# x first in the load queue, latent products on row halves, and score banks given back in pairs: a four-layer transformer stack on eight Trainium2 cores

## The chip, the cores and the metric

The kernel runs on the eight cores of one Trainium2 chip. Each core takes two of the sixteen sequences (512 tokens of 256 features each) and all the weights; the cores don't exchange anything. The metric is the device time of the slowest core, in microseconds (us). The names of the engines: PE is TensorE (matrix products; its weight loads are shown as PEld), DVE is VectorE, ACT is ScalarE, POOL is GpSimd, and SP is SyncE, which issues most of the DMAs.

## The reference

Six layers, one after the other, each added to its input. Cut to what is computed:

```python
x = x + 0.5 * L0_ffn(layernorm(x))      # A: 3 cycles of a 4-layer network, which gives a coupling per token
x = x + L0_attn(layernorm(x))           # B: causal attention from latents, 16 heads, rope
x = x + 0.5 * L0_ffn(layernorm(x))      # C: as A
x = x + 0.5 * L1_ffn(layernorm(x))      # D: 64 small networks of 16 hidden units
x = x + L1_attn(layernorm(x), ...)      # E: strided attention, then a ReLU network (256-1024-256)
x = x + 0.5 * L1_ffn(layernorm(x))      # F: as D

# L0_ffn, per cycle:
tf = sigmoid(gelu(gelu(gelu(out @ w1 + b1) @ w2 + b2) @ w3 + b3) @ w4 + b4)
out = out + (0.1 + r * (0.7 * gf + 0.3 * tf - 0.5) * 2) * twist(out)   # gf: the same for a whole sequence
# L0_attn:
kv = x @ W_kv                            # 64 latents
kv = kv * rsqrt(mean(kv * kv) + eps) * g_kv
q_c = x @ W_q                            # 128 latents
k, v = [kv @ W_kdec | rope(x @ W_krope)], kv @ W_vdec
q = [q_c @ W_qdec | rope(q_c @ W_qrope)]
out = softmax(causal(q @ k.T) / sqrt(48)) @ v @ W_o
```

## The kernel before, in words

**Steps and orders.** The work is cut into steps such as `1:max.B.3.0`: sequence 1, operation `max`, stage B, group of four heads 3, round 0. Four tables written out by hand, `ORDER_PE`, `ORDER_DVE`, `ORDER_ACT` and `ORDER_POOL`, say in which order each engine does its part of the steps; nothing is reordered afterwards, and each engine waits on semaphores for what it needs. In `ORDER_PE` a step also names the bank of PSUM it writes, after `@`. PSUM has eight banks of 128 x 512 values, and `take` makes PE wait until the former job of the banks has been read. The two sequences are interleaved: while one is in attention (B), the other is in a network (A or C).

**Stage A (and C)**, per half of a sequence (256 tokens): `xt` transposes the normalized tokens, then three cycles of `h1`, `h2`, `h3`, `tf` (PE products, an ACT function after each) and `mix` (four DVE operations, lines 955 to 958), then `back` transposes again. `gc` is the small network of the whole sequence (128x1 products). `stats` and `normal` are the layer norm (lines 938 to 946).

**Stage B**, per sequence: `kv` gives 64 latents per token, `latent` and `kvt` scale them (line 980) and transpose them into KVT, whose rows 64 to 127 hold nothing that counts: the weights `w_kdec` have zeros there, so `content ... k` is one product of 128 rows by 512 tokens; the values `v` are four products of 64 rows by 256 columns. `ql` makes the query latents. `rope` and `content` steps make queries and keys, 32 rows for each head, four heads to a group. Per group, `max` makes coarse scores in three rounds (line 1023 reads the largest of each row), `shift` puts the maxima into the queries, `exp` makes the fine scores in three rounds (line 1326 takes exponents into PR, line 1461 masks them on POOL), `sum` multiplies them with the values, `divide` normalizes, and `att`, `proj` close the layer. A `max` or `exp` job has four banks, one for each head of the group. A DVE or ACT operation reads all four at once (DVE's last round has two such reads, of different columns), and the job is given back with one semaphore count.

**Loads.** SP issues the loads of sequence 0's x (two halves of 256 KB), while ACT issues three parts of the tensor `first` (the weights of stage A: 416, 160 and 5.5 KB). Then SP issues the x of sequence 1 and all other weights. PE waits once for the whole of `first` ahead of the first `h1`. DVE's `prepare` step scales some of `first`, and `prepare_rest` waits until every other load has landed and then rewrites weights (lines 1135 to 1158).

Of the kernel before, what the change touches and what calls it, by code (L numbers as in the profile page):

```python
# [21 lines left out]
P = 128  # L22
# [32 lines left out]
1:exp.B.3.2@4 1:max.B.0.1@0 1:max.B.0.2@4 1:rope.B.1.k@0 1:content.B.1.q@1 1:shift.B.0@2 1:content.B.1.k@3
1:max.B.2.0@4 1:sum.B.3.0@0 1:sum.B.3.1 1:sum.B.3.2 1:rope.B.1.q@1 1:exp.B.0.0@4 1:divide.B.3@0 0:xt.B.1@2
0:back.A.0@1 1:max.B.2.1@4 1:exp.B.0.1@0 1:exp.B.0.2@4 1:sum.B.0.0@0 0:xt.B.0@1 1:sum.B.0.1 1:max.B.2.2@4
1:sum.B.0.2 0:rope.B.0.k@1 0:ql.B@0 1:shift.B.2@1 1:max.B.1.0@4 0:rope.B.0.q@0 1:divide.B.0@1 0:kv.B@2 1:max.B.1.1@4
# [182 lines left out]
def build(nc, ins, out):  # L241
# [16 lines left out]
    with ctx:  # L258
# [202 lines left out]
        with nc.Block() as block:  # L461
# [1153 lines left out]
```

## Time and profile before

| | us |
|---|---|
| median of 3 runs (501.85 to 502.07) | 501.94 |
| the profiled execution's own time | 503.31 |
| its span, first to last instruction of the slowest core | 501.4 |
| spans of the eight cores | 493.6 to 501.4 |
| PE busy | 429.8 (86%) |
| DVE busy | 315.2 (63%) |
| ACT busy | 266.8 (53%) |
| POOL busy | 130.7 (26%) |

The profile is that of the slowest core. A busy share is an average over stages with different limits, so it says only that no engine but PE is near its limit on the whole; what holds a stage back is read from the rows below. A timeline row reads: start, length, engine, line, operation, what it writes and reads, its shape, how many were merged; in brackets the idle time before it and what ended it. An f32 product appears as two records of PE (`x2`), since the values are multiplied in two passes; products of QK (fp32r) and of masks (bf16) appear as one.

### The profile page before, as it was taken

The page shows a single profiled execution, that of the slowest core. Times are in us where ns is not written, and L with a number is a line of the kernel's source. Part 1 is how long each engine was busy: PE and PEld are TensorE (multiplying, and loading weights), DVE is VectorE, ACT ScalarE, POOL GpSimd, SP SyncE. Part 2 cuts the span into 40 slices and gives each one's busy share as a digit, 9 for nine tenths or more (in the row PEclk, how much of TensorE's full clock was granted, in tenths as well). Part 3 has the DMA queues.
Part 4 walks back from the last instruction along what each step waited for, and adds up shares of the span by engine and source line. Part 5 has one row for each costly group of instructions (what it writes and reads, how often), then busy time and mean ns, then how long its engine had stood idle before and what let it go on. Part 6 is the DMA issues. An engine that isn't in the chain of part 4 may idle for free.

```text
span 501.4 us, 8833 instructions; the slowest of 8 cores (493.6 to 501.4 us)
## 1 busy us (share of the span) xinstructions
PE 429.8 (86%) x3376; PEld 293.3 (58%) x3376; DVE 315.2 (63%) x690; ACT 266.8 (53%) x477; POOL 130.7 (26%) x141
## 2 busy tenths in 40 slices
PE   0998899879887999799797899968899899998953
PEld 0876664564455467657554676743464466887831
DVE  4325958978483597468767337689664730588384
ACT  1567635634324654854685175589654555157032
POOL 2820116423332460130343400011400130171040
PEclk9999999869798999899998699999997899999975
DMA  7780000000000000000000000000000000000002
GB/s 188 187 274 0 0 1 1 1 3 1 1 1 1 2 1 2 1 1 1 1 3 3 0 0 1 1 0 2 1 1 1 0 1 1 1 1 1 0 1 84
DMA packets 8408, 9.70 MB, mean 19 GB/s; under 512 B 2160, under 2 KB 6832, under 8 KB 8368
## 3 DMA queue, kind: packets, MB, share of 16 engines
q1 hardware_dynamic: 7936, 8.56, 5.9%
q10 hardware_dynamic: 432, 0.60, 0.5%
q8 instruction: 27, 0.44, 0.4%
q14 instruction: 13, 0.11, 0.1%
HBM read 8.10 MB, written 1.05 MB: 18 GB/s over the span
## 4 chain that ended last, share of the span: by engine, by line
PE 65%; DVE 18%; ACT 9%; issue 4%; DMA 2%; POOL 1%; SPq 0%; DVEq 0%; ACTq 0%
PE ps L587 58%; DVE MX L1023 4%; PE ps L616 4%; ACT PR L1326 4%; PE ps L602 3%; DVE other L1074 2%; DMA X<-in_L_attn_x 2%; DVE stats L938 1%; POOL rstd L1424 1%; DVE X L1113 1%; ACT other L1356 1%; DVE XN L946 1%; DVE SCRATCH L990 1%; DVE mv L928 1%; ACT other L1259 1%
## 5 line engine op out<-in xcount | busy, mean ns | idle before, releaser
L587 PE MATMUL ps<-QK 32*128 32x512 f32 (+6 forms) x1128 | 75.1, 371 | 16.1 <-DVE MX L1023 7.0
L1326 ACT ACTIVATE PR<-ps 128x1536 f32<-128x1536 f32 (+4 forms) x44 | 63.0, 1453 | 34.0 <-PE ps L587 33.9
L1424 POOL TENSOR_TENSOR rstd<-var,neg_half 128x2 f32<-128x2 f32 (+1 forms) x34 | 26.4, 777 | 200.2 <-DVE var L931 198.8
L587 PEld LDWEIGHTS ps<-QK 32*128 32x128 f32 (+1 forms) x1128 | 48.6, 202 | 48.5 <-issue 24.1
L1023 DVE TENSOR_REDUCE MX<-ps 128x4 f32<-128x2048 f32 (+3 forms) x32 | 46.8, 1485 | 15.8 <-PE ps L587 15.8
L587 PE MATMUL ps<-XT,first 128*128 128x256 f32 x192 | 48.9, 405 | 4.1 <-ACT other L1255 1.6
L587 PEld LDWEIGHTS ps<-XT,first 128*128 128x128 f32 x192 | 37.7, 202 | 12.4 <-issue 4.1
L587 PE MATMUL ps<-other,first 128*128 128x256 f32 x144 | 39.5, 394 | 2.5 <-ACT other L1245 1.5
L1031 DVE TENSOR_REDUCE MX<-ps 128x2 f32<-128x1024 f32 (+6 forms) x32 | 27.5, 903 | 20.4 <-PE ps L587 20.4
L616 PE MATMUL ps<-ident,XN 128*128 128x128 f32 x112 | 20.4, 321 | 20.9 <-DVE XN L946 19.0
L1461 POOL TENSOR_SCALAR_AFFINE_SELECT PR<-PR 128x512 f32<-128x512 f32 (+1 forms) x24 | 19.8, 827 | 64.8 <-ACT PR L1326 64.7
L1356 ACT ACTIVATE other<-ps,columns 128x256 f32<-128x256 f32 x64 | 31.3, 581 | 4.9 <-PE ps L587 4.9
L1239 ACT ACTIVATE other<-ps,first 128x256 f32<-128x256 f32 x48 | 20.1, 471 | 24.5 <-PE ps L587 24.5
L1446 POOL TENSOR_TENSOR SCRATCH<-SCRATCH 128x512 f32<-128x512 f32 x16 | 20.3, 1271 | 45.9 <-DVE SCRATCH L993 45.9
L616 PEld LDWEIGHTS ps<-ident,XN 128*128 128x128 f32 x112 | 15.3, 166 | 29.0 <-DVE XN L946 24.7
L1074 DVE SCALAR_TENSOR_TENSOR other<-other,columns 128x256 f32<-128x256 f32 x56 | 30.7, 548 | 1.7
L587 PEld LDWEIGHTS ps<-other,first 128*128 128x128 f32 x144 | 25.0, 189 | 10.1 <-ACT other L1245 4.4
L587 PE MATMUL ps<-XT,w_up 128*128 128x256 f32 x128 | 29.7, 382 | 0.0
L587 PE MATMUL ps<-w_down,other 128*128 128x256 f32 x128 | 28.3, 379 | 0.0
L587 PEld LDWEIGHTS ps<-XT,w_up 128*128 128x128 f32 x128 | 23.6, 190 | 4.8 <-issue 1.8
L587 PEld LDWEIGHTS ps<-w_down,other 128*128 128x128 f32 x128 | 24.2, 190 | 3.3
L955 DVE TENSOR_TENSOR other<-other,XT 128x256 f32<-128x256 f32 x24 | 10.0, 418 | 24.8 <-ACT other L1259 24.7
(167 smaller groups left out, 799.1 us busy)
## 6 DMA issues: line engine op xcount, KB each, us to landing
X<-in_L_attn_x SPq DMA_DIRECT2D x4, 256.0 KB, 7.7
w_up<-in_L_attn_W SPq DMA_DIRECT2D x1, 1024.0 KB, 11.6
w_down<-in_L_attn_W SPq DMA_DIRECT2D x1, 1024.0 KB, 14.0
out<-X SPq DMA_DIRECT2D x4, 256.0 KB, 2.4
rows<-in_rows SPq DMA_DIRECT2D x1, 640.0 KB, 7.5
SCRATCH<-in_W_query_pairs SPq DMA_DIRECT2D x1, 512.0 KB, 7.2
w_krope<-in_L_attn_W_krope SPq DMA_DIRECT2D x1, 512.0 KB, 7.5
SCRATCH<-in_L_attn_Wqkv SPq DMA_DIRECT2D x1, 512.0 KB, 8.5
```

The lines of the kernel that those rows point to most:

```text
L587: return pe.matmul(dst, lhsT, rhs, start=start, stop=stop, skip_group_check=True)
L602: last = pe.transpose(dst[:, t * P:(t + 1) * P], src(t), ident[:])
L616: last = pe.transpose(dst[:, f * HALF + t * P:f * HALF + (t + 1) * P], src[:, t, f * P:(f + 1) * P], ident[:])
L1023: last = dve.tensor_reduce(MX[:, q, t, MAX_ROW::ROWS], ps[:, b:b + 4, first[0]:first[0] + nk[0]], AX_X, ALU.max)
L1031: last = dve.tensor_reduce(MX[:, q, t0:t0 + len(parts), at], src.rearrange("p j (t k) -> p t j k", k=nk), AX_X, ALU.max)
L1074: last = dve.scalar_tensor_tensor(g, u[:, j, :], c_mw2[:, j:j + 1], g, ALU.mult, ALU.add)
L1239: last = act.activation(H1[:, q, h, m, :], src[:, m * HALF:(m + 1) * HALF], ACT.Gelu, bias=c_b1[:, m:m + 1])
L1326: last = act.activation(PR[0:m, own, first:first + heads, lo:T], ps[0:m, b + first:b + first + heads, 0:T - lo], ACT.Exp, scale=SCALE[s])
L1356: last = act.activation(U[:, q, h, j, :], src, ACT.Relu, scale=c_mw1[:, j:j + 1], bias=c_mb1[:, j:j + 1])
L1424: pool.tensor_tensor(rstd[:, q, own], var[:, q, own], neg_half[:, own], ALU.pow).then_inc(rstd_ready.sem, 1)
L1446: pool.tensor_tensor(a, a, b, ALU.add).then_inc(rope_sum.sem, 1)
L1461: pool.affine_select(out=p, in_=p, compare_op=ALU.is_ge, fill=0.0, base=0, pattern=[[0, 4], [0, n], [1, P]], channel_multiplier=-1).then_i ...
```

## The change

Five things change together:

1. **Loads.** SP issues x of sequence 0, then the parts of `first`, then x of sequence 1 and the rest; ACT issues none. The weights of the `gc` network have a semaphore of their own, so the first `h1` doesn't wait for them. `w_kdec` and `w_vdec` are loaded twice, into rows 0 to 63 and 64 to 127.
2. **Latent products.** KVT holds the latents twice, in rows 0 to 63 and 64 to 127 (`latent_scaled` writes both halves). A `content ... k` job of stage B becomes two products of 64 rows by 256 tokens that write two banks; the four products of `v` alternate between the halves of the rows.
3. **Banks.** `take` counts the release of banks in pairs. A `max` or `exp` job of four banks is given back in two parts.
4. **Reads.** Each part is read by an operation of its own, of two heads: DVE's `max` in stage B, and ACT's `exp` wherever it read four heads at once. In stage E the maxima were already read by pairs.
5. **Orders.** All four tables are new.

```diff
 ORDER_PE = """
-0:xt.A.0@0 0:xt.A.1@1 0:h1.A.0.0@0 1:xt.A.0@1 1:xt.A.1@2 0:gc.A.0@3 0:h1.A.0.1@4 1:h1.A.0.0@0 1:h1.A.0.1@1
+0:xt.A.0@0 0:xt.A.1@1 0:h1.A.0.0@0 0:h1.A.0.1@1 1:xt.A.1@2 0:gc.A.0@3 1:xt.A.0@0 1:h1.A.0.1@1 1:gc.A.0@0 0:gc.A.1@2
...
-            loads.append((w_kdec[:], ins["W_kdec_heads"]))
+            for a in (0, 64):
+                loads.append((w_kdec[a:a + 64], ins["W_kdec_heads"][0:64]))
...
                 for h in range(HALVES):
                     load_x(sp, 0, h)
-
-            @block.scalar
-            def _(act):
                 for to, at, n in FIRST_PARTS:
-                    act.dma_start(first[:, to:to + n], ins["first"][:, at:at + n]).then_inc(loaded_first, 16)
+                    sp.dma_start(first[:, to:to + n], ins["first"][:, at:at + n]).then_inc(loaded_first, 16)
+                to, at, n = GC_PART
+                sp.dma_start(first[:, to:to + n], ins["first"][:, at:at + n]).then_inc(loaded_gc, 16)
...
-                    for b in range(bank, bank + width):
-                        last_job[b] = J[key]
+                    FREED[key] = []
+                    for b in range(bank, bank + width, 2):
+                        released[b] += 1
+                        FREED[key].append((b, released[b]))
+                        last_job[b:min(b + 2, bank + width)] = [FREED[key][-1]] * min(2, bank + width - b)
...
-                        product(key, [(w_kdec[:, own], KVT[:, q, :])])
+                        b = bank_of(*key)
+                        dst = take(b, *key, width=2)
+                        for a in range(2):
+                            rows = slice(64 * a, 64 * a + 64)
+                            last = mm(dst[:, a, 0:HALF], w_kdec[rows, own], KVT[rows, q, tokens(a)])
+                        last.then_inc(full[b], 1)
...
-                        for t in range(TT):
-                            last = mm(dst[:, t // 2, (t % 2) * C:(t % 2 + 1) * C], KVT[0:64, q, t * P:(t + 1) * P],
-                                      w_vdec[:])
+                        for t in (0, 2, 1, 3):
+                            rows = slice(32 * (t - t % 2), 32 * (t - t % 2) + 64)
+                            last = mm(dst[:, t // 2, (t % 2) * C:(t % 2 + 1) * C], KVT[rows, q, t * P:(t + 1) * P],
+                                      w_vdec[rows])
...
-                        last = dve.tensor_scalar(LTZ[:, q, t, 0:64], LT[:, q, 64 * t:64 * t + 64],
+                        own = LT[:, q, 64 * t:64 * t + 64].unsqueeze(1).broadcast_to([P, 2, 64])
+                        last = dve.tensor_scalar(LTZ[:, q, t, :].rearrange("p (a n) -> p a n", a=2), own,
                                                  rstd[:, q, t:t + 1], None, ALU.mult)
...
-                    if s == "B":
-                        for t, first, nk in parts:
-                            last = dve.tensor_reduce(MX[:, q, t, MAX_ROW::ROWS],
-                                                     ps[:, b:b + 4, first[0]:first[0] + nk[0]], AX_X, ALU.max)
+                    for pair in (0, 1):
+                        at = slice(MAX_ROW + 2 * ROWS * pair, MAX_ROW + 2 * ROWS * pair + ROWS + 1, ROWS)
+                        banks = slice(b + 2 * pair, b + 2 * pair + 2)
+                        if s == "B":
+                            for t, first, nk in parts:
+                                last = dve.tensor_reduce(MX[:, q, t, at], ps[:, banks, first[0]:first[0] + nk[0]],
+                                                         AX_X, ALU.max)
...
-                    freed(last, "max", s, q, g, m)
+                        freed(last, "max", s, q, g, m, part=pair)
...
-                    for first, heads, m in [(0, 4, P)] if sizes[1] == sizes[0] else [(0, 2, sizes[0]), (2, 2, sizes[1])]:
+                    for pair, m in enumerate(sizes):
                         if m:
-                            last = act.activation(PR[0:m, own, first:first + heads, lo:T],
-                                                  ps[0:m, b + first:b + first + heads, 0:T - lo], ACT.Exp, scale=SCALE[s])
-                    freed(last, "exp", s, q, g, r)
+                            heads = slice(2 * pair, 2 * pair + 2)
+                            last = act.activation(PR[0:m, own, heads, lo:T], ps[0:m, b + 2 * pair:b + 2 * pair + 2, 0:T - lo],
+                                                  ACT.Exp, scale=SCALE[s])
+                            freed(last, "exp", s, q, g, r, part=pair)
```

**The first place: DVE at the start.** The rows are instructions in the order in which the engine takes them; `XN<-X,mv,rstd` is the normalization of sequence 0 and lines 1120 to 1127 are `prepare`. Before:

```order
L931 TENSOR_SCALAR var<-mv 128x2
L1120 TENSOR_SCALAR cn_w<-cn_w,first 64x128
L1121 TENSOR_SCALAR gc_w<-gc_w,first 64x128
L1122 TENSOR_SCALAR derived<-first 128x1
L1123 TENSOR_SCALAR derived<-first 128x1
L1125 TENSOR_SCALAR derived<-derived,first 128x1
L1126 TENSOR_SCALAR derived<-derived,first 128x1
L1127 TENSOR_SCALAR derived<-derived 128x1
L946 TENSOR_SCALAR XN<-X,mv,rstd 128x256 x4
```

And now (the same instructions, lines 944, 959 and 1138 onward):

```order
L944 TENSOR_SCALAR var<-mv 128x2
L959 TENSOR_SCALAR XN<-X,mv,rstd 128x256 x4
L1138 TENSOR_SCALAR cn_w<-cn_w,first 64x128
L1139 TENSOR_SCALAR gc_w<-gc_w,first 64x128
L1140 TENSOR_SCALAR derived<-first 128x1
```

The four normalizing operations moved ahead of `prepare`, which waits for `first`.

**The second place: PE in the first attention (stage B of sequence 1).** `ps<-QK` are coarse scores, `mask_rows` their causal mask, `other,w_kdec` a `content ... k` job, and `other,first` and `other,cn_w` are `h2`, `h3` and `tf` jobs of the last cycle of sequence 0's stage A. Before:

```order
L587 MATMUL ps<-other,first 128x256 x2
L587 MATMUL ps<-other,w_kdec 128x512
L587 MATMUL ps<-other,w_qrope 128x512
L587 MATMUL ps<-other,first 128x256 x2
L587 MATMUL ps<-QK 128x384 x8
L587 MATMUL ps<-mask_rows,ident_rows 128x128 x4
L587 MATMUL ps<-mask_rows,ident_rows 128x96 x4
L587 MATMUL ps<-mask_rows,ident_rows 128x64 x4
L587 MATMUL ps<-mask_rows,ident_rows 128x32 x4
L587 MATMUL ps<-other,first 128x256 x2
L587 MATMUL ps<-other,cn_w 128x256 x2
L587 MATMUL ps<-QK 128x128 x8
```

And now, at the same group of scores (its `w_kdec` job is two products of 256 columns):

```order
L591 MATMUL ps<-other,w_kdec 128x256 x2
L591 MATMUL ps<-other,w_qrope 128x512
L591 MATMUL ps<-QK 128x384 x8
L591 MATMUL ps<-mask_rows,ident_rows 128x128 x4
L591 MATMUL ps<-mask_rows,ident_rows 128x96 x4
L591 MATMUL ps<-mask_rows,ident_rows 128x64 x4
L591 MATMUL ps<-mask_rows,ident_rows 128x32 x4
L591 MATMUL ps<-XT,w_krope 128x512 x2
L620 MATMUL ps<-ident,XN 128x128 x4
L591 MATMUL ps<-QK 128x128 x8
```

The jobs of sequence 0's last cycle no longer stand between the rounds of scores; they are done ahead of the attention. A `w_krope` job and a transposition of sequence 0 stand there instead.

**The third place: DVE in the same attention.** `MX<-ps` are the reads of the maxima, one of them 128x4 (four heads). `SCRATCH` rows are a rope step, `QK<-ps,QK` a content or shift step. Before:

```order
L1023 TENSOR_REDUCE MX<-ps 128x4 x3
L990 TENSOR_TENSOR SCRATCH<-ps,rope_sin 128x512
L991 TENSOR_TENSOR SCRATCH<-ps,rope_cos 128x512
L993 STREAM_SHUFFLE SCRATCH<-SCRATCH 128x512
L1006 TENSOR_TENSOR QK<-ps,QK 128x512
L1040 SCALAR_TENSOR_TENSOR QK<-ps,QK 128x512
L1023 TENSOR_REDUCE MX<-ps 128x4
```

And now:

```order
L1044 TENSOR_REDUCE MX<-ps 128x2 x4
L1004 TENSOR_TENSOR SCRATCH<-ps,rope_sin 128x512
L1005 TENSOR_TENSOR SCRATCH<-ps,rope_cos 128x512
L1007 STREAM_SHUFFLE SCRATCH<-SCRATCH 128x512
L1058 SCALAR_TENSOR_TENSOR QK<-ps,QK 128x512
L1044 TENSOR_REDUCE MX<-ps 128x2 x2
```

Each read became two reads of two heads (128x2), next to each other in the queue.

## Rows read from the trace of the kernel before

**Rows 1.** All cores: span, mean granted clock of TensorE (1.0 is full speed).

```profile
core 1: 501.4 us, clock 0.931
core 2: 493.6 us, clock 0.947
```

**Rows 2.** The page's chain of waits: shares of the span by engine, by line.

```profile
PE 65%; DVE 18%; ACT 9%; issue 4%; DMA 2%; POOL 1%; SPq 0%; DVEq 0%; ACTq 0%
PE ps L587 58%; DVE MX L1023 4%; PE ps L616 4%; ACT PR L1326 4%; PE ps L602 3%; DVE other L1074 2%; DMA X<-in_L_attn_x 2%; DVE stats L938 1%; POOL rstd L1424 1%; DVE X L1113 1%; ACT other L1356 1%; DVE XN L946 1%; DVE SCRATCH L990 1%; DVE mv L928 1%; ACT other L1259 1%
```

**Rows 3.** Windows: length, PE, PEld, DVE, ACT, POOL busy (count), clock, DMA share, GB/s.

```profile
80.00:100.00 20.00, 17.65 (x164) 10.31 (x164) 18.16 (x28) 13.84 (x23) 11.55 (x10) 0.93 0.00 1
100.00:120.00 20.00, 17.00 (x220) 11.68 (x224) 15.07 (x24) 7.37 (x7) 4.89 (x6) 0.73 0.01 2
...
60.00:180.00 120.00, 103.84 (x1080) 63.17 (x1081) 83.51 (x153) 57.27 (x80) 46.16 (x43) 0.90 0.01 1
```

**Rows 4.** Timeline of the start, DVE and PE.

```profile
9.42 0.75 DVE L938 BATCH_NORM_STATS2 stats<-X 128x6 f32<-128x256 f32 x2 [0.36 <-DMA X<-in_L_attn_x]
10.56 0.27 DVE L1120 TENSOR_SCALAR cn_w<-cn_w,first 64x128 f32<-64x128 f32 x1
12.28 1.97 PE L616 MATMUL ps<-ident,XN 128*128 128x128 f32 x8 [12.28 <-DVE XN L946]
```

**Rows 5.** Windows of the first ten us (columns as in rows 3).

```profile
0.00:5.00 5.00, 0.00 (x0) 0.00 (x0) 0.96 (x8) 1.28 (x1) 1.10 (x9) 1.00 0.48 116
5.00:10.00 5.00, 0.00 (x0) 0.00 (x0) 1.75 (x7) 0.00 (x0) 0.71 (x1) 1.00 0.89 244
```

**Rows 6.** The end of the loads (a window) and prepare_rest (timeline, DVE).

```profile
35.00:40.00 5.00, 5.00 (x26) 4.36 (x24) 0.00 (x0) 2.46 (x6) 0.00 (x0) 1.00 0.22 72
...
45.52 0.21 DVE L1135 TENSOR_REDUCE derived<-ident 128x1 f32<-128x64 f32 x1
50.07 0.91 DVE L1158 MEMSET MX<- 128x1024 f32 x1 [0.16 <-issue]
```

**Rows 7.** Timeline of PE: values and content products of sequence 1.

```profile
80.14 1.99 PE L587 MATMUL ps<-w_vdec,other 64*128 64x256 f32 x8
82.06 1.12 PE L587 MATMUL ps<-other,w_qdec 128*128 128x512 f32 x2
83.03 1.88 PE L587 MATMUL ps<-other,w_kdec 128*128 128x512 f32 x4
84.74 1.88 PE L587 MATMUL ps<-XT,w_krope 128*128 128x512 f32 x4
```

**Rows 8.** Timeline of PE: four f32 products side by side on the array.

```profile
343.90 1.07 PE L587 MATMUL ps<-PR,VE 128*32 128x512 f32 x8
```

**Rows 9.** Groups by shape, whole span: count | busy, mean ns | idle before.

```profile
L1326 ACT ACTIVATE PR<-ps 128x2048 f32<-128x2048 f32 x14 | 26.2, 1878 | 18.8 <-PE ps L587 18.8
...
L1023 DVE TENSOR_REDUCE MX<-ps 128x4 f32<-128x2048 f32 x8 | 18.3, 2289 | 2.2 <-PE ps L587 2.2
...
L1023 DVE TENSOR_REDUCE MX<-ps 128x4 f32<-128x1024 f32 x8 | 9.7, 1214 | 0.0
...
L1326 ACT ACTIVATE PR<-ps 128x1024 f32<-128x1024 f32 x8 | 8.2, 1029 | 3.9 <-PE ps L587 3.9
```

**Rows 10.** The page's groups of the two reading lines (columns as in rows 9).

```profile
L1326 ACT ACTIVATE PR<-ps 128x1536 f32<-128x1536 f32 (+4 forms) x44 | 63.0, 1453 | 34.0 <-PE ps L587 33.9
L1023 DVE TENSOR_REDUCE MX<-ps 128x4 f32<-128x2048 f32 (+3 forms) x32 | 46.8, 1485 | 15.8 <-PE ps L587 15.8
```

**Rows 11.** Waits, whole span: total us, times, longest.

```profile
PE ps L587 <- ACT PR L1326: 12.6, 12, 2.4
PE ps L587 <- DVE MX L1023: 7.0, 5, 2.2
```

**Rows 12.** Timeline of PE between rounds of scores.

```profile
87.38 1.13 PE L587 MATMUL ps<-other,first 128*128 128x256 f32 x4
...
97.42 1.11 PE L602 MATMUL ps<-ident,MX 128*128 128x128 f32 x4 [2.22 <-DVE MX L1023]
```

More of the change, by code:

```diff
@@ L55 @@
[L55 to L58, printed above, removed]
-0:content.B.0.q@1 1:max.B.1.2@4 1:exp.B.2.0@0 1:shift.B.1@4 0:kvt.B@5 1:exp.B.1.0@0 1:exp.B.1.1@4 1:sum.B.2.0@0
@@ new lines @@
+0:h1.C.0.0@0 0:h2.C.0.1@1 0:gc.C.1@2 0:h2.C.0.0@0 0:h3.C.0.1@1 0:gc.C.2@2 0:h3.C.0.0@0 0:tf.C.0.1@1 1:v.E@2
+0:tf.C.0.0@0 0:h1.C.1.1@1 1:max.E.0.2@3 1:content.E.1.k@0 0:h2.C.1.1@7 0:h1.C.1.0@1 1:max.E.0.3@2 0:h3.C.1.1@0
+0:h2.C.1.0@1 0:tf.C.1.1@0 1:shift.E.0@2 1:max.E.2.0@3 0:h3.C.1.0@7 0:tf.C.1.0@7 0:h1.C.2.1@0 1:shift.E.2@1
+1:max.E.1.0@2 0:h2.C.2.1@0 0:h1.C.2.0@1 0:h3.C.2.1@0 1:max.E.1.1@2 0:h2.C.2.0@1 0:tf.C.2.1@0 0:h3.C.2.0@6
+1:exp.E.2.0@1 1:shift.E.1@0 0:tf.C.2.0@5 0:back.C.1@6 1:exp.E.1.0@0 1:exp.E.0.0@4 1:sum.E.2.0@0 0:back.C.0@1
@@ new lines @@
+0:xt.D.1@2 1:exp.E.1.1@3 1:sum.E.1.0@1 0:inner.D.1@2 1:divide.E.2@0 1:max.E.3.0@3 0:xt.D.0@7 1:sum.E.1.1
+1:sum.E.0.0@0 0:inner.D.0@3 1:exp.E.0.1@4 1:shift.E.3@1 1:divide.E.1@2 0:mout.D.1@1 1:exp.E.0.2@4 1:exp.E.0.3@6
+1:sum.E.0.1 1:sum.E.0.2 1:exp.E.3.0@1 0:mout.D.0@5 1:sum.E.0.3 1:divide.E.0@0 1:sum.E.3.0@1 0:xt.E.1@2 0:xt.E.0@0
+1:divide.E.3@1 0:content.E.1.q@0 1:att.E.1@1 1:att.E.0@2 0:content.E.1.k@3 0:content.E.0.q@0 0:content.E.2.k@1
+0:max.E.1.0@4 0:v.E@2 0:max.E.1.1@3 0:content.E.3.q@7 0:content.E.0.k@0 0:shift.E.1@1 1:proj.E.1@2 0:exp.E.1.0@3
@@ new lines @@
+1:mix.A.0.1 1:mix.A.0.0 0:mix.A.0.0 0:mix.A.0.1 0:prepare_rest.B 1:mix.A.1.1 1:mix.A.1.0 0:mix.A.1.0 1:mix.A.2.1
+0:mix.A.1.1 1:back.A.1 1:mix.A.2.0 1:stats.B.1 1:back.A.0 1:stats.B.0 1:normal.B.1 1:normal.B.0 0:mix.A.2.0
+0:mix.A.2.1 0:back.A.0 0:stats.B.0 1:latent.B 1:rope.B.0.k 1:kvt.B 0:normal.B.0 1:rope.B.2.k 1:rope.B.2.q
+1:content.B.2.q 1:content.B.0.k 0:back.A.1 1:content.B.2.k 0:stats.B.1 1:content.B.3.q 1:rope.B.3.q 1:max.B.2.0
+1:content.B.3.k 0:normal.B.1 1:max.B.2.1 1:rope.B.3.k 1:max.B.2.2 1:content.B.0.q 1:rope.B.0.q 1:shift.B.2
@@ L477, in build @@
                 loads.append((c_qkb[own], ins["columns"][HEAD_ROWS * (j % 2):HEAD_ROWS * (j % 2) + ROWS, j // 2:2 * PAIRS:2]))
-            loads.append((w_vdec[:], ins["L0_attn_W_vdec"]))
+            for a in (0, 64):
+                loads.append((w_vdec[a:a + 64], ins["L0_attn_W_vdec"]))
             two_tiles("L0_attn_W_o", w_o[:])
@@ L537, in read_out, with freed @@
         def read_out(eng, *key):
-            b, n = J[key]
+            b, n = FREED[key][-1]
             eng.wait_ge(free[b], n)
-        def freed(ins_, *key):
-            ins_.then_inc(free[J[key][0]], 1)
+        def freed(ins_, *key, part=0):
+            ins_.then_inc(free[FREED[key][part][0]], 1)
         def scratch(*step):
@@ L569, in _ @@
             def _(pe):
-                count, last_job = [0] * 8, [None] * 8
+                count, released, last_job = [0] * 8, [0] * 8, [None] * 8
                 def take(bank, *key, width=1):
```

268 lines of the change are left out of this document (133 added, 135 removed).

## The prediction

> **What bounds the kernel now.** I read the cores first, then the chain of waits, then the stretches. Eight cores do the same work, and the slowest has the lowest clock: core 1 takes 501.4 us at a mean of 0.931, core 2 takes 493.6 at 0.947 [rows 1]. A mean 0.016 lower over 501 us is 16 us more at the lower level (1.2 instead of 2.4 GHz), in which 8 us of full-speed work are lost; the spans differ by 7.8. So where the clock is low PE is mostly what the core waits for. The chain says the same: PE holds 65% of it, DVE 18%, ACT 9%, and single lines of the two that read scores (1023 on DVE, 1326 on ACT) about 4% each [rows 2]. 65% of 501.4 is 326 us of the 429.8 that PE is busy, so of a microsecond taken from PE I count 0.76 as seen by the end. The stretch that differs is the first attention: from 60 to 180 us PE is busy 103.8 of 120 and DVE 83.5, but from 80 to 100 DVE has 18.2 of 20, and the clock then falls to 0.73 from 100 to 120 [rows 3]. There DVE is next in line.
>
> **The start.** Statistics of x's second half begin at 9.42, released by its DMA, and PE's first product stands at 12.28, 2.86 later [rows 4]. x of sequence 0 is 0.52 MB. The DMAs moved 116 GB/s x 5 us = 0.58 MB in the first five us and 244 x 5 = 1.22 MB in the next five [rows 5]; in these, x shared with `first` (0.58 MB), issued by ACT, and with x of sequence 1. Alone in front x would have landed by about 5; I allow 0.9 for the sixteen engines not ending together and take 5.9. PE then starts at 8.8, which is 3.5 earlier. `first`'s 0.42 MB for `h1` land at 5 + (0.52 + 0.42 - 0.58)/0.244 = 6.5, by 8 with the spread, before `h1` asks. The four normalizations stand ahead of `prepare` now, so its wait for `first` (line 1120 ran at 10.56 [rows 4]) no longer stands before them. SP issues three DMAs more ahead of sequence 1's x, but PE asks for that one only after three further jobs. I take -3.0, between 0 and -4.5.
>
> The Trainium skill says in "DMA: Bandwidth & Descriptors", section "Issuing engines are not separate DMA queues", that DMAs started by different engines run on the same 16 DMA engines and interleave, so only issue time is saved by using several. By that rule the move changes what lands first and no total, and the trace agrees as far as 0.52 MB of x was not complete before 9.4 us though 0.58 MB had moved by 5.
>
> **The wait for all other loads.** The loads end between 35 and 40 (DMA share 0.22 in that window), and `prepare_rest` runs on DVE from 45.52 to 50.98 [rows 6]: it waits for nothing now. Behind it in DVE's queue stand the mixes of the next cycle. Both orders put it behind four mixes, but these were two cycles of sequence 1 and are now the first cycle of both sequences, over by about 35: a half-sequence's cycle is eight products of 256 columns at 0.43, 3.5 us, and from 9 on four of them with transposes and ACT's part lie ahead. So DVE will stand until 38 to 39.5, run 5.5 us and be free at about 44.5. PE has meanwhile the second cycle of four half-sequences, 14 us of products, so nearly everything is covered; without the cover it would cost up to 3. On the other side, the 5.5 us at 45 to 51 delayed mixes then, and those are freed. I take 0, from -1.5 to +3.
>
> **The latent products.** Four records with `w_kdec` take 84.74 - 83.03 = 1.71 us, so 0.86 per job; the eight records with `w_vdec` take 82.06 - 80.14 = 1.92 [rows 7]. Side by side on the array f32 products do run: eight records of 512 columns in four column tiles take 1.07 us, where one after another they would take eight times 0.43 [rows 8]. Pairs of 64-row products don't occur before, so the bounds are 0 (no overlap) and the half: 8 x 0.43 = 3.4 for the contents and 2 x 0.86 = 1.7 for the values. The values' 1.92 holds 8 x 0.216 = 1.73 (half of a 512-column record's 0.43) and 0.19 for going into and out of 64-row work. Each of the eight content jobs now has that too, so it saves 0.43 - 0.19 = 0.24, together 1.9. With the values 3.6; times 0.76 is -2.7, from 0 to -5.1.
>
> "TensorEngine Tiling (Array Packing)" of the Trainium skill, section "Key Properties", says that changing the tiling mode drains TensorE, which speaks against short 64-row jobs among 128-row ones. The 0.19 above agrees with it. With the rule the products give the 2.7 taken; if the content jobs lost nothing at their ends they would give 5.1 x 0.76 = 3.9.
>
> **The split reads.** DVE: a read of 2048 values takes 2289 ns, of 1024 takes 1214, so two cost 2 x 1214 - 2289 = 139 ns more; per group there are four more reads, in eight groups 32: 4.5 us of DVE. ACT: 2 x 1029 - 1878 = 180 ns more for each of the 30 exponents of four heads (14 of 2048 values, 16 of 1536), 5.4 us [rows 9]. How much of that is on the path: the chain has 4% = 20 us of line 1023's 46.8 and 4% = 20 of line 1326's 63.0 [rows 2, 10], that is 0.43 and 0.3. So +1.9 and +1.6, and up to +9.9 if all of it counts. The DVE operations behind a read start 0.14 later, among them the shift that the exponents wait for.
>
> **Banks given back in pairs.** PE stood 12.6 us until line 1326 was done (12 times, 2.4 at most) and 7.0 until line 1023 was (5 times) [rows 11]. Two banks come free after about half a read now, 0.9 to 1.1 us earlier, which takes away most of such a wait if the next job needs only these two. A next job of four banks gains nothing and waits 0.14 to 0.18 longer. 17 waits, of which I take a little over a sixth to be helped fully: -3, from +1 to -10.
>
> **The orders.** All steps are the same, so PE has the same sum apart from the above. What moves most: sequence 0's last cycle of stage A, whose jobs stood between rounds of sequence 1's scores (one at 87.38 [rows 12]; in all an `h1`, two each of `h2`, `h3`, `tf`, 12 products at 0.43, about 5 us, and the way back), is done ahead of the attention, with ropes and contents of sequence 0 there instead. Even so PE waited 2.22 at 97.42 for the maxima [rows 12]. As PE's sum up to the end of that attention is unchanged, I take 0, from -8 to +8.
>
> **The sum.** Against the profiled execution's own 503.3: -3.0 + 0 - 2.7 + 1.9 + 1.6 - 3.0 + 0 = -5.2, so 498.1. That execution is 1.4 over the median of the runs (501.94), so 496.7 there.
>
> **The rivals.**
>
> *DVE takes over in the first attention (slower).* Place: 65 to 180 us. For it: DVE had 18.2 of 20 us at 80 to 100 [rows 3], its reads there become dearer by 16 x 0.139 = 2.2, maxima of sequence 0 now stand ahead of the end of sequence 1's attention (net one four-head read, 2.3), and the PE work that needed little of DVE is gone as filling. At DVE's pace there, 83.5 of 120 = 0.70, 4.5 us of DVE are 6.4 us of time. PE idles more, and I add 1.5 for three more us at the lower clock. Pairs then help nothing. 503.3 - 3.0 - 2.7 + 1.0 (the reads elsewhere) + 1.6 + 6.4 + 1.5 = 508.1, less 1.4 is 506.7. It decides from where DVE is busy more than about 95 of these 115 us. Against it: PE was the longer one over the whole stretch.
>
> *The change doesn't do what it says (no change).* 64-row products follow one another and the early start is given back at the wait for all loads: 503.3 + 1.9 + 1.6 - 3.0 = 503.8, less 1.4 is 502.4. For it: the loads end at the same time whatever goes first. Against it: rows 8, and the cover worked out above.
>
> *Pairs and orders at their good end (much faster).* -10 instead of -3: 491.1, less 1.4 is 489.7. For it: 501.4 us of span hold only 429.8 of busy PE, some of that at half speed, so there is room. Against it: half of what stands behind a read needs all four banks.
>
> **How the numbers follow.** A measurement of this kernel can tell about 0.2%, 1 us, from no change. The forecast (493.5 to 500.9) has 0.44, the much faster case 0.17, no change (500.9 to 502.9) 0.11, and slower 0.28. So 0.61 faster, 0.11 same, 0.28 slower. The range takes in both neighbours' values: 487 to 508; the forecast's own is 493.5 to 500.9.
>
> **What would show it.** Start: PE's first product near 9 instead of 12.28; if it is past 11, x was not first in effect. Loads: `prepare_rest` directly behind a DVE wait ended by a DMA. Products: content jobs 0.4 to 0.65 us apart, values near 1.0; if 0.86 and 1.9, no overlap. Reads: 64 DVE reads of two heads in stage B, those of 1024 values near 1.2 us; DVE near 320 us, ACT near 272. Pairs: PE's waits for lines 1023 and 1326 (1044 and the new exponent line) sum to less than 19.6; if to more, the term is wrong. Orders: the end of sequence 1's attention (its `att` jobs) 1 to 9 us earlier than before; later than before by 4 or more would mean that the slower rival is right. The prediction is wrong altogether if the first attention gets longer by more than the start gained.

## The result: 23.5 us faster, four and a half times what was predicted

The changed kernel takes 478.52 us, the kernel before 502.0 measured beside it: a ratio of 0.9535 (95% interval 0.948 to 0.9591). I had said 496.7, between 487 and 508, so the direction was right, and size and range were wrong. In some executions some of the cores run at a lower clock and take longer, in the kernel before too; times below are of executions without that, and the median span of the cores that don't show it ("core span": 496.0 for the kernel before, 473.9 for the changed one) stands beside them. The core span of the kernel before, measured beside the later runs, lay between 495.6 and 497.2, so a difference of about 1.5 us or less shows nothing.

The page of the changed kernel, busy times (1) and chain (4); its profiled execution took 479.42 us:

```profile
span 477.7 us, 8975 instructions; the slowest of 8 cores (471.3 to 477.7 us)
PE 417.7 (87%) x3392; PEld 283.5 (59%) x3392; DVE 316.1 (66%) x722; ACT 267.6 (56%) x507; POOL 130.3 (27%) x141
PE 54%; DVE 24%; ACT 6%; issue 5%; SPq 4%; DMA 3%; POOL 2%; DVEq 0%; ACTq 0%; POOLq 0%
```

Against the table of before and [rows 2]: PE is busy 12.1 us less, DVE and ACT hardly more, and PE's idle time fell from 501.4 - 429.8 = 71.6 to 477.7 - 417.7 = 60.0 us. That core of the kernel before had a lower clock than the other seven; by the medians of the cores PE is busy 416.9 us instead of 423.4, and idle 59.1 instead of 71.7. The windows that answer to [rows 3] (same columns), and the one of 40 to 60 before:

```profile
40.00:60.00 20.00, 17.30 (x81) 13.41 (x79) 16.11 (x48) 14.21 (x33) 0.15 (x1) 1.00 0.00 0
```

and the changed kernel:

```profile
60.00:180.00 120.00, 107.83 (x1261) 64.82 (x1259) 98.01 (x204) 61.71 (x97) 51.16 (x47) 0.96 0.01 2
...
40.00:60.00 20.00, 14.42 (x52) 11.37 (x52) 10.04 (x29) 8.94 (x21) 0.00 (x0) 0.83 0.00 1
60.00:80.00 20.00, 18.77 (x85) 11.86 (x83) 19.20 (x55) 10.14 (x22) 5.75 (x6) 1.00 0.00 0
80.00:100.00 20.00, 17.89 (x157) 9.97 (x157) 19.24 (x38) 10.43 (x18) 9.80 (x9) 0.91 0.01 2
100.00:120.00 20.00, 17.48 (x252) 11.01 (x255) 15.01 (x29) 9.79 (x14) 9.82 (x9) 0.83 0.01 2
```

From 60 to 180 DVE does 98.0 us of work instead of 83.5, and the granted clock is 0.96 instead of 0.90. Worse than before is 40 to 60: PE is busy 14.42 instead of 17.30, at a clock of 0.83 instead of 1.00.

The waits of PE over the whole span (total, times, longest), which answer to [rows 11]:

```profile
PE ps L620 <- DVE XN L959: 15.4, 7, 7.0
PE ps L591 <- DVE other L1092: 9.1, 5, 4.0
PE ps L591 <- ACT PR L1349: 8.0, 9, 1.4
PE ps L591 <- DVE XT L970: 5.3, 1, 5.3
PE ps L591 <- DVE MX L1044: 4.8, 6, 1.7
```

The waits for the two reading lines sum to 12.8 instead of 19.6. (With the new orders alone, below, they are 9.7 + 4.2 = 13.9, so most of this isn't the work of the pairs.) A new one stands among them, 5.3 us once, for a mix.

What the new orders do is seen at the place of [rows 12]. PE, changed kernel:

```profile
91.92 2.86 PE L591 MATMUL ps<-XT,w_krope 128*128 128x512 f32 x4
94.58 1.06 PE L620 MATMUL ps<-ident,XN 128*128 128x128 f32 x4
95.57 0.69 PE L591 MATMUL ps<-QK 32*128 32x128 f32 x8
...
96.91 1.98 PE L591 MATMUL ps<-XT,w_q 128*128 128x512 f32 x4
98.73 1.89 PE L591 MATMUL ps<-w_kv,XT 128*128 128x64 f32 x16
100.46 0.61 PE L606 MATMUL ps<-ident,MX 128*128 128x128 f32 x4
102.28 1.43 PE L591 MATMUL ps<-QK 32*128 32x512 f32 x20 [0.38 <-DVE QK L1058]
```

Behind the last scores of a group PE used to stand 2.22 us until the maxima were read. Now `ql` and `kv` of sequence 0 (w_q, w_kv, 3.5 us) lie there, and the transposed maxima follow without a gap.

### The profile page after: what moved, and what is told of

It reads as the page before. It is cut to its first block, busy times and chain, and to the rows that moved or that the text cites. A ratio compares the mean times of both kernels' runs of the same rounds, so it can differ in the third digit from the quotient of the medians.

```text
span 477.7 us, 8975 instructions; the slowest of 8 cores (471.3 to 477.7 us)
## 1 busy us (share of the span) xinstructions
PE 417.7 (87%) x3392; PEld 283.5 (59%) x3392; DVE 316.1 (66%) x722; ACT 267.6 (56%) x507; POOL 130.3 (27%) x141
## 4 chain that ended last, share of the span: by engine, by line
PE 54%; DVE 24%; ACT 6%; issue 5%; SPq 4%; DMA 3%; POOL 2%; DVEq 0%; ACTq 0%; POOLq 0%
PE ps L591 49%; DVE other L1092 4%; SPq L1539 4%; DVE MX L1044 3%; DMA w_down<-in_L_attn_W 3%; ACT PR L1349 3%; PE ps L606 3%; PE ps L620 2%; DVE stats L951 2%; DVE XN L959 1%; POOL rstd L1447 1%; DVE SCRATCH L1004 1%; DVE SCRATCH L1007 1%; DVE mv L941 1%; DVE SCRATCH L1005 1%
## 5 line engine op out<-in xcount | busy, mean ns | idle before, releaser
L591 PE MATMUL ps<-QK 32*128 32x512 f32 (+6 forms) x1128 | 72.4, 359 | 14.3 <-ACT PR L1349 7.3
L1349 ACT ACTIVATE PR<-ps 128x1024 f32<-128x1024 f32 (+3 forms) x74 | 64.8, 939 | 29.6 <-PE ps L591 29.4
L591 PEld LDWEIGHTS ps<-QK 32*128 32x128 f32 (+1 forms) x1128 | 46.4, 194 | 40.4 <-issue 36.3
L1044 DVE TENSOR_REDUCE MX<-ps 128x2 f32<-128x256 f32 (+2 forms) x64 | 48.8, 818 | 12.6 <-PE ps L591 12.5
L591 PEld LDWEIGHTS ps<-XT,first 128*128 128x128 f32 x192 | 37.3, 199 | 12.3 <-issue 6.7
L591 PE MATMUL ps<-other,first 128*128 128x256 f32 x144 | 39.5, 401 | 1.2 <-ACT other L1263 0.4
L620 PE MATMUL ps<-ident,XN 128*128 128x128 f32 x112 | 19.4, 302 | 15.4 <-DVE XN L959 15.4
L591 PEld LDWEIGHTS ps<-other,first 128*128 128x128 f32 x144 | 26.1, 196 | 8.8 <-ACT other L1263 3.0
L620 PEld LDWEIGHTS ps<-ident,XN 128*128 128x128 f32 x112 | 13.7, 153 | 24.7 <-DVE XN L959 19.8
L591 PE MATMUL ps<-w_down,other 128*128 128x256 f32 x128 | 28.1, 379 | 0.0
L591 PEld LDWEIGHTS ps<-w_down,other 128*128 128x128 f32 x128 | 24.2, 190 | 3.3
```

Source lines behind the costliest of these rows:

```text
L591: return pe.matmul(dst, lhsT, rhs, start=start, stop=stop, skip_group_check=True)
L620: last = pe.transpose(dst[:, f * HALF + t * P:f * HALF + (t + 1) * P], src[:, t, f * P:(f + 1) * P], ident[:])
L1044: last = dve.tensor_reduce(MX[:, q, t, at], ps[:, banks, first[0]:first[0] + nk[0]], AX_X, ALU.max)
L1349: last = act.activation(PR[0:m, own, heads, lo:T], ps[0:m, b + 2 * pair:b + 2 * pair + 2, 0:T - lo], ACT.Exp, scale=SCALE[s])
```

## Experiments: which part

To see where a kernel gains, I count the columns of all products that PE has issued (those on a quarter of the array, 32 rows or 32 columns of it, as a quarter) and note when each share of the total is reached (median of the undisturbed cores). "Ahead" below is the time by which a kernel reaches it earlier than the kernel before:

| share of PE's columns | before, us | new orders alone | changed | old orders, rest changed |
|---|---|---|---|---|
| 5% | 37.3 | 1.8 | 5.0 | 2.0 |
| 10% | 63.0 | 6.5 | 3.2 | 1.9 |
| 20% | 110.7 | 7.9 | 4.1 | 0.3 |
| 40% | 199.6 | 15.4 | 15.4 | -2.1 |
| 60% | 288.7 | 17.9 | 16.4 | -3.4 |
| 80% | 396.3 | 24.2 | 23.0 | -0.7 |
| 100% | 489.5 | 20.6 | 20.5 | -0.7 |

A kernel with the same tables as "new orders alone" up to 60% (below) was 13.3 ahead at 40% instead of 15.4, so 2 us in this table say nothing.

**New orders alone.** The kernel before with the four tables of the changed one.

> The kernel before with the four new tables of orders and nothing else of the change (each job keeps one release, latent products of 128 rows, old loads). Theory O (the orders do it: finer interleaving of the two sequences fills PE's waits in every stage): 481 to 487 us, 15 to 21 below the kernel before. Rival P (the banks given back in pairs do it): 496 to 502. Rival I (the new orders are good only together with the pairs, since they put jobs on banks that come free by halves): 488 to 496, and PE's waits for the lines that read scores sum to more than 20 us instead of the 8 to 15 of the changed kernel.

Measured 481.1 us (480.9 to 481.8): 20.8 of the 23.5 us. The theory that the orders do it stands. From 40% of the work on, this kernel and the changed one are within 1.5 us of each other. Its page:

```profile
PE 418.1 (87%) x3376; PEld 283.9 (59%) x3376; DVE 313.6 (65%) x690; ACT 265.7 (55%) x477; POOL 129.9 (27%) x141
```

The products are the same as before, so the 429.8 - 418.1 = 11.7 us that PE is less busy are products no longer done at the lower clock; the idle time is 479.4 - 418.1 = 61.3 instead of 71.6, which is 10.3. The two halves make the 22.0 between the spans. By the medians of the cores PE is 7.8 less busy and 11.3 less idle.

**Old orders, all else changed** (contents of keys as one 128-row product).

> The changed kernel with the old four tables; its content products of keys in the first attention are single products of 128 rows as before, because the two-bank form stands still under the old bank numbers. All other parts are there: loads, values in row pairs, pairs of banks, split reads. Theory O: 498 to 502, 0 to 4 below the kernel before (my prediction's terms without the orders and without 1.4 us of the contents gave 498). Rival P: 482 to 490. Rival I: 498 to 504.

Core span 495.8, against 496.0: nothing. Two windows of core 5, columns as in [rows 3], and below them one of the kernel before, also core 5:

```profile
80.00:100.00 20.00, 14.10 (x161) 8.58 (x163) 18.51 (x31) 10.92 (x19) 8.48 (x7) 0.88 0.00 1
60.00:180.00 120.00, 103.23 (x1118) 62.89 (x1120) 85.83 (x167) 55.92 (x87) 47.74 (x44) 0.93 0.01 2
```

```profile
60.00:180.00 120.00, 103.11 (x1091) 62.70 (x1092) 85.16 (x154) 56.92 (x78) 47.57 (x44) 0.93 0.01 1
```

At 80 to 100 core 5 of the kernel before had PE busy 16.15 and DVE 18.17, so PE does 2 us less here, and DVE about the same. Over 60 to 180 the two kernels do the same. By the table the 2 us won at the start are gone by 20% of the work, in a stretch where DVE is nearly full; that DVE takes them, as my slower rival had it, fits this but isn't shown, and the 85.8 of 120 us are far from the 95 of 115 that I had named as its sign.

**Four-head reads, one release**, and **split reads, one release**, both in the changed kernel:

```diff
-                    for b in range(bank, bank + width, 2):
-                        released[b] += 1
-                        FREED[key].append((b, released[b]))
+                    released[bank] += 1
+                    FREED[key].append((bank, released[bank]))
+                    last_job[bank:bank + width] = [FREED[key][-1]] * width
```

> The changed kernel with four-head reads and one release for each job, as before; orders, loads and latent products stay changed. Theory O: 475 to 481, as the changed kernel (478.5) within 3, since 3.5 us of split reads go and a few us of waits come. Rival P: 490 to 500. Rival I: 484 to 492. In the profile PE's waits for the two reading lines tell: O has them under 15 us in all, P and I above 20.

> The changed kernel with the split reads (two heads each), but one release for each job, at the end of the second read. It separates the early release from the price of the split. Four-head reads with one release gave spans 2.5 us longer than the changed kernel's on cores at the same clock. If the early release is worth my -3.0 and the split costs my +3.5: 480 to 484, which is 1 to 3 above the joined form (about 481). If the split costs nothing seen at the end: 480 to 481.5, as the joined form. If both are worth nothing: 478 to 479.

Core spans 477.4 and 482.0 (times of the second 485.4, 485.4 and 490.1, above all that I had expected). PE's waits for the two reading lines, four-head reads (core 3):

```profile
PE ps L590 <- ACT PR L1347: 9.4, 9, 1.4
PE ps L590 <- DVE MX L1040: 4.6, 6, 1.5
```

and split reads with one release (core 2):

```profile
PE ps L590 <- ACT PR L1348: 11.3, 14, 1.6
PE ps L590 <- DVE MX L1043: 5.5, 9, 1.6
```

14.0 and 16.8, against 12.8 with two releases. So splitting the reads costs 482.0 - 477.4 = 4.6, giving two banks back early brings 482.0 - 473.9 = 8.1, and the pair is worth 3.5, in this kernel with the new orders. Neither "both are worth nothing" nor the rival that pairs carry the gain holds.

**Maxima joined, exponents split**, with prepare_rest later (that kernel, core span 469.1, is below).

> The changed kernel with prepare_rest later, and DVE's maxima of stage B read four heads at once with one release, while ACT's exponents stay split with two. It takes 4.5 us from DVE, half of it at 60 to 180 us, where DVE is 94 to 99% busy for 40 us. If DVE's busy time bounds there: 470 to 472.5. If the early release of two banks is worth more than the 0.14 us for each read (one release with both reads split cost some 6 us): 475 to 479.

476.3 and 478.7, core span 470.1. The two times lie in the second range, but the core span is only 1.0 longer, which is inside the noise, so on DVE what the split costs and what the early release brings nearly cancel. If the parts add, the net 3.5 is mostly ACT's; no run has ACT's part by itself.

## Experiments: where the orders gain

Each of these is the kernel before, with one set of tables until a step is done and the other from there on.

**New until both attentions are over, then old**; **the reverse**; **old through the first attention, then new**:

> The kernel before, with the new orders until the first two attentions are over (the last proj step of sequence 0's stage B, about 60% of PE's work) and the old orders from there on. With all new orders the same code took 481.4 us, with all old ones 501.9. Theory S (the gain is the sum of small ones in every stretch; by the traces PE was 17.9 us ahead at 60% of its work and 20.6 at the end): 482 to 487. Rival T (the second half carries it, since PE was furthest ahead, 24.2 us, at 80%): 490 to 500. Rival C (neither half alone brings it, because the places where the halves meet cost as much): over 492 here and in the next kernel both.

> The counterpart: old orders until the last proj step of sequence 0's stage B, new orders from there. Theory S: 496 to 501 (20.6 - 17.9 = 3 us gained). Rival T: 485 to 492. Rival C: over 500.

> The kernel before, with the old orders until the last proj step of sequence 1's stage B (about 37% of PE's work) and the new ones from there. Theory S: at that point PE was 12 us ahead with the new orders, so these are lost and 8 to 10 remain: 490 to 495. If the first attention, the only stretch that I looked at in the prediction, were the whole gain: 500 to 502. If it were none of it: 481 to 484.

Measured 489.6 and 489.8 (core span 485.0); core span 497.9; 501.2 (core span 498.5). New orders for the first 60% keep 12.2 us; new ones for the last 40% alone bring nothing, and new ones for all behind the first attention bring nothing. The last time is what I had expected if the first attention were the whole gain, but by the first kernel what comes before 60% isn't the whole gain. The stretches don't add.

A part of this is the joint, where one set of tables hands over to the other. Counted as in the table, the first kernel is 14.4 us ahead at 50% and 9.2 at 70%, across its joint. The second goes from 2.0 behind at 55% to 5.5 behind at 65%, and is 1.4 ahead at 80%. The third is level at 35%, 6.3 behind at 40% and 2.4 ahead at 80%. So behind a joint the new orders do gain, and the joint has cost about as much. Whether it costs this because the work that the new orders expect wasn't handed over, or because steps and banks of two tables don't fit, these runs don't separate.

**Old until sequence 1's stage A is over, then new**; **new until sequence 0's stage A is over, then old**:

> The kernel before, with the old orders until stage A of sequence 1 is over (its last back step) and the new orders from there; those run the rest of sequence 0's stage A ahead of sequence 1's attention. All new orders took 481.4 us, all old ones 501.9, and the kernel with old orders through the whole first attention 501.2. Theory F (what is gained hangs on how the first attention is interleaved, with sequence 0 no more than one stage behind): 481 to 486, so the order within stage A matters little. Rival G (stage A gives its own 5 to 6 us, by which PE was ahead at 10% of its work): 486 to 490. Rival J (any joint between old and new costs, wherever it is): over 492.

> The kernel before with the new orders through stage A of both sequences (until sequence 0's last back step) and the old orders from there. With all new orders (481.4 us) PE was 6.5 us ahead of the kernel before at 10% of its work, and the kernel with the old stage A and all the rest new took 491.5 to 493.6. Theory H (stage A's new order is worth about 8 us by itself, and needs nothing that follows): 493 to 496. Rival K (it pays only with the first attention's new order; the old one doesn't take up sequence 0's early lead, since its other steps come at the old places): 499 to 503.

491.5 and 493.6 (core span 484.6), around the 492 from which I had J; and 501.0 (eight executions, 497.1 to 502.4), a ratio to before of 0.998 (0.9928 to 1.0032). The first is 1.1 us behind the kernel before at 10%, and 12.3 ahead at the end: so much is the new order from the first attention on worth without stage A's, its joint included. The second is 6.6 ahead at 10% and 0.8 at 20%. Its windows, core 4:

```profile
40.00:60.00 20.00, 19.64 (x90) 15.76 (x90) 12.81 (x36) 14.53 (x33) 0.00 (x0) 1.00 0.00 1
60.00:80.00 20.00, 18.21 (x75) 10.54 (x73) 17.68 (x45) 8.76 (x19) 7.89 (x8) 1.00 0.00 0
80.00:100.00 20.00, 13.60 (x143) 7.52 (x142) 16.00 (x22) 9.03 (x13) 9.99 (x8) 0.78 0.01 2
```

PE is full at 40 to 60 and has 13.60 of 20 at 80 to 100, at a clock of 0.78: sequence 0's last cycle is done, and the old order puts nothing in its place. From 75 to 105 PE waits 7.0 us for the reads of the maxima, in the kernel before 4.0. So stage A's new order brings nothing by itself, as rival K had it. Both kernels have a joint, so how much of the missing gain is the want of fillers is not shown.

**The kernel before with prepare_rest later**, behind the last mixes of sequence 1's stage A.

> The kernel before with one step moved: prepare_rest (5.5 us of DVE) stands behind the last mixes of sequence 1's stage A instead of behind its second cycle. If stage A's gain comes mostly from where prepare_rest stands (it held four mixes from 45.5 to 51.0 us, and PE was 17.3 of 20 us busy at 40 to 60): 496 to 499.5. If it comes from running the cycles of the two sequences side by side: 500.5 to 503.5.

Slower, core span 504.3, which neither expected. On core 0 prepare_rest now ran from 55.8 to 61.2 us, and behind it stood the addition of sequence 1's `back` step (line 964), which PE needs before it can use the bank again. PE there:

```profile
56.55 0.60 PE L602 MATMUL ps<-ident,XT 128*128 128x128 f32 x4
62.10 2.05 PE L587 MATMUL ps<-other,first 128*128 128x256 f32 x4 [4.95 <-DVE X L964]
```

At 60 to 80 the clock was 0.74, where core 0 of the kernel before had 1.00. So the step was now too late, and the run can't say whether stage A's gain lies in that step's place. With the new orders alone the step ran from 38.4 to 43.8, no wait of PE between 30 and 60 us was longer than 0.2, and PE was busy 19.66 of the 20 us at 40 to 60; whether that is due to the step's place or to the side-by-side cycles was not shown.

## Experiments: the start, the loads and the products

In the changed kernel the start is as early as hoped, and then DVE and PE stand (DVE first, then PE):

```profile
39.35 0.22 DVE L1153 TENSOR_REDUCE derived<-ident 128x1 f32<-128x64 f32 x1 [5.23 <-DMA w_down<-in_L_attn_W]
...
44.85 0.43 DVE L968 TENSOR_TENSOR other<-other,XT 128x256 f32<-128x256 f32 x1
```

```profile
7.04 2.12 PE L620 MATMUL ps<-ident,XN 128*128 128x128 f32 x8 [7.04 <-DVE XN L959]
...
46.22 3.75 PE L591 MATMUL ps<-XT,first 128*128 128x256 f32 x8 [5.33 <-DVE XT L970]
```

DVE reaches prepare_rest at 34.1, the last load lands at 39.3, and the mixes of the second cycle are late, which the `h1` jobs of the third cycle need; PE waits 5.3 us and then takes 3.75 us for eight records that took 1.89 before the wait.

**prepare_rest later**, behind three mixes more, in the changed kernel:

```diff
-1:mix.A.0.1 1:mix.A.0.0 0:mix.A.0.0 0:mix.A.0.1 0:prepare_rest.B 1:mix.A.1.1 1:mix.A.1.0 0:mix.A.1.0
+1:mix.A.0.1 1:mix.A.0.0 0:mix.A.0.0 0:mix.A.0.1 1:mix.A.1.1 1:mix.A.1.0 0:mix.A.1.0 0:prepare_rest.B
```

> The changed kernel with one step moved: the rewriting of the weights (prepare_rest, which waits on DVE until all loads have landed) stands behind the second cycle's first three mixes (two of sequence 1, one of sequence 0) instead of ahead of them. In the changed kernel DVE stands 5.2 us at 34 to 39.3 and then rewrites till 44.8, and PE stands 5.3 us to 46.2 and then runs at half speed. If that wait is on the path (my theory): 470 to 474 us, 4 to 8 below the changed kernel, PE without an idle time over 2 us between 38 and 50. If the time is given back in the first attention, where DVE is nearly full: 477 to 479.

473.4 us (472.7 to 473.8), core span 469.1: 5.1 (by core spans 4.8) below the changed kernel, as my theory had it, and faster than both kernels. The same place of PE there:

```profile
40.26 1.89 PE L591 MATMUL ps<-XT,first 128*128 128x256 f32 x8
41.98 2.32 PE L591 MATMUL ps<-other,first 128*128 128x256 f32 x10
44.14 0.59 PE L591 MATMUL ps<-other,cn_w 128*128 128x256 f32 x2
44.57 1.89 PE L591 MATMUL ps<-XT,first 128*128 128x256 f32 x8
```

**`first` issued by ACT again**, with prepare_rest later:

> The changed kernel with prepare_rest later, and the weights of stage A issued by ACT beside x as before. PE's first product will stand at 10 to 12 instead of 7 us. If the early start is kept to the end once prepare_rest doesn't eat it: 477 to 479 (3 to 5 above 473.8). If it is given back anyway, where DVE is full in the first attention: 473 to 475.5.

476.6 to 478.4, core span 473.0: PE starts at 10.83 instead of 7, and 3.9 us are missing at the end. So the earlier issue of `first` is kept to the end, once nothing eats it. (The run puts back the issue by ACT alone; the rest of the earlier start, 10.83 instead of 12.28, was not tested singly.)

**64-row products one after the other**, with prepare_rest later:

> The changed kernel with prepare_rest later (which alone took 473.8 us) and all 64-row products on rows 0 to 63, so they follow one another: the contents of keys go from about 0.4 to 0.86 each, the values from 1.0 to 1.9 (8 contents, 2 values, 5.5 us of PE). If a microsecond of PE counts 0.76 as I priced it: 477 to 479. If PE isn't the bound where these products stand (DVE is 94 to 99% busy from 60 to 100 us): 473 to 475.5.

480.2 and 482.4, core span 476.7, 7.6 longer: above the dearer expectation. PE, changed kernel:

```profile
80.21 1.14 PE L591 MATMUL ps<-other,w_kdec 64*128 64x256 f32 x8
...
84.50 1.13 PE L591 MATMUL ps<-w_vdec,other 64*128 64x256 f32 x8
```

And with the products one after the other:

```profile
77.37 1.99 PE L591 MATMUL ps<-other,w_kdec 64*128 64x256 f32 x8
...
82.08 1.99 PE L591 MATMUL ps<-w_vdec,other 64*128 64x256 f32 x8
```

Two content jobs, or one of values, take 1.99 - 1.14 = 0.85 more. There are eight content jobs and two of values: 4 x 0.85 + 2 x 0.85 = 5.1 us of products. PE was busy 423.0 instead of 413.8, which is 9.2 more, so other products ran at the lower clock (mean 0.953 instead of 0.961 on these cores), and the end came 7.6 later. A microsecond of products counted 1.5, where I had priced 0.76.

**No pause.** Twelve products that nothing reads, ahead of the first `h1` of the second cycle.

```diff
+                    if (s, q, k, h) == ("A", 1, 1, 1):
+                        for _ in range(12):
+                            mm(dst[:, 0:HALF], cn_w1[:, 0, 0:P], first[:, 256:512])
```

> The changed kernel with twelve products of 256 columns more, which nothing reads: PE does them (5.2 us at full speed) in the bank of the first h1 of the second cycle, in the 5.3 us in which it waited for DVE, so they add nothing to the path if they fit. In the changed kernel the clock was 0.83 at 40 to 60 and the eight records behind that wait took 3.75 us instead of 1.89. If the low level follows from the pause: the eight records take about 1.9 us, the clock is 1.00 there, and the time falls by 2 to 5 us, to 474 to 477. If the low level comes whatever PE did: 478 to 480, with the same 3.7 us.

The edit doesn't do what I had expected of it: PE's 5.3 us wait is at the first `h1` of the third cycle, not of the second. The products ran at 28.1 to 33.3, and pushed what follows back by 4.9 us, so that PE was still busy when the mixes came. Their row, the window, and the eight records that stood behind the wait:

```profile
28.10 5.34 PE L591 MATMUL ps<-first 128*128 128x256 f32 x24
```

```profile
40.00:60.00 20.00, 19.65 (x88) 15.53 (x87) 12.89 (x35) 15.37 (x34) 0.00 (x0) 1.00 0.00 1
```

```profile
45.77 1.97 PE L591 MATMUL ps<-XT,first 128*128 128x256 f32 x8
```

477.7 us (476.4 to 478.7), core span 472.1. The clock stays at 1.00 and the eight records take 1.97 us, as without the pause in the kernel with prepare_rest later (1.89): the lower level follows from the pause. At the next job of `cn_w` PE is 3.3 us earlier (49.73 instead of 53.00). The time fell by only 0.8 (core span 1.8), less than the 2 to 5 expected; at 60 to 80 DVE has 19.28 of 20 us busy here too, which is where I look for the rest without having shown it. "TensorE: Matmul & The Clock Gate" of the Trainium skill, section "What's actually happening", says that PE's clock has two levels and falls to the lower one when PE idles. By that rule a pause is paid twice, and the trace agrees: 3.75 us against 1.97 for the same records.

## Why the prediction was wrong, step by step

- **The start** (-3.0): PE's first product at 7.04, 5.2 earlier; the step was right and too small. The 3.9 of it that were tested singly bring 3.9 at the end if nothing eats them.
- **The wait for all other loads** (0, up to +3): wrong. It costs 4.8 us. I had DVE stand until 38 to 39.5 (it was 39.3), and covered PE with "the second cycle of four half-sequences, 14 us of products". But PE began that cycle at 28.4, when DVE had not yet reached its wait (34.1), and 12 of its 64 records stood in PE's queue behind the first `h1` of the third cycle, which needs a mix behind prepare_rest. So PE was through at 40.9: the cover was 6.8 us from the start of DVE's wait, and DVE's wait and rewriting took 10.7.
- **Latent products** (-2.7, to -5.1): two neighbouring content jobs take 1.07 us from the first start to the next product, so 0.53 each; but only one pair are neighbours, and the six others stand alone and take 0.63 at the full clock, where I had 0.62. Values take 1.06, as said. The products save 2 x 0.33 + 6 x 0.23 + 2 x 0.86 = 3.8 us, where I had 3.6. The share 0.76 was the wrong number: 1.5 was measured. The rule on changes of the tiling mode ("TensorEngine Tiling (Array Packing)" of the Trainium skill, section "Key Properties") agrees with the starts: 0.32 instead of 0.216 us on the way in and 0.31 on the way out, the 0.19 that I took, but once for two neighbouring jobs.
- **Split reads** (+3.5): 4.6, though DVE and ACT are busy only 2.5 and 1.9 us more than with the new orders alone, not 4.5 and 5.4 (316.1 and 267.6, where I had said 320 and 272). The means of the rows rose as I had reckoned (64 reads of 818 ns are 52.4 us, 32 of 1485 are 47.5), but the two reads of a job overlap in the record, and the busy time of the line is 48.8 instead of 46.8. **Banks in pairs** (-3.0): -8.1, inside its range. Together -3.5 instead of +0.5. The sign that I had named, waits that sum to less than 19.6, was met, but the new orders alone meet it too (13.9).
- **The orders** (0, from -8 to +8): this step failed; it was -20.8. What I said would show it came true and misled: sequence 1's `att` is 6.7 us earlier (175.1 to 168.4, medians of the cores), within my 1 to 9. I had argued that PE's sum of work is unchanged, and looked at one attention. The sum says nothing on waits and clock, and the new orders gain behind the first attention too: with them alone PE is 12.2 us ahead at 35% of its work, about where that attention ends, and 20.6 at the end. The bound could have been read from the profile: PE idle 71.6 us, and a mean clock of 0.931 [rows 1], by which up to 0.069 x 501 = 35 us of full-speed work are lost. An order can give back any part of both; the new ones gave back 10.3 and 11.7 (by the medians of the cores 11.3 and 7.8). Which property of the new tables does it (the cycles side by side, the fillers in the attention, the banks) stays open.
- **DVE takes over** didn't come to pass in the changed kernel, though DVE is 19.2 of 20 busy at 60 to 100, 93.2 of the 115 us that I had named (against my limit of about 95), and 24% of the chain: PE has other work there. Under the old orders it isn't shown either.
- The terms found singly are -3.9 (start), +4.8 (loads), -3.5 (reads and banks), and for the latents 3.8 us of products, which would be some -5.7 if the 1.5 holds for them: together -8.3. The changed kernel is only 2.6 faster than the new orders alone (core spans: 3.0). That the parts overlap can be seen, but how the missing 5 to 6 us divide stays open.

## What to carry to other kernels

Price a new order by the idle time and the low-clock time that it can take away over the whole kernel, not by the sum of work, and not at one place. An order that makes one stage dense takes away work that covered waits in the next; here the new order of stage A brought nothing with the old order behind it. Test it with the orders of the next stage, not alone. The Trainium skill says in "Perfetto Trace Analysis", section "Optimization Strategy", that regimes with different most-contended engines may gain from interleaving; here the new orders, which among other things run the second attention's first steps inside the first one's waits, gave 20.8 us, and all other edits 2.6 on top. When a start moves forward, look for each wait on the loads behind it: those don't move, and belong behind everything that can run before they land, but no later than their first user needs: moved too far, the same step made the kernel before 8 us slower (core spans).

## What I had not expected of the hardware

A PE pause of 5.3 us made the next eight records take 3.75 instead of 1.89 us; with products that nobody reads ahead of it, and so no pause, they took 1.97. And a microsecond of PE products more in the attentions cost 1.5 us at the end, with PE 9.2 us longer busy for 5.1 us of products.
